# A decoder layer's last stage: eight pair sums moved from VectorE to GpSimd, and the norm's slopes made for two pairs at once

## What was changed

For pairs 0 to 7 GpSimd makes a second addition, of `early` and the summed rows, into `acc`; VectorE's addition for them goes, and `combine` waits for GpSimd. SyncE's fetches behind these pairs wait for GpSimd's second addition. `slopes` makes one reciprocal and one product for a whole pair, and for the pairs in the loop and the two behind it for two pairs at once. ScalarE takes the deviations of pairs 4 and 5 before it normalises either.

```diff
--- before.py
+++ after.py
@@ -2562,6 +2562,7 @@
         psh = k.ps("psh", [P, FB, SLOTS])
         w_in, w_ready, rows_gone = k.sem("w_in"), k.sem("w_ready"), k.sem("rows_gone")
         y_free, all_back, summed, marked = k.sem("y_free"), k.sem("all_back"), k.sem("summed"), k.sem("marked")
+        got_done, two_aside = k.sem("got_done"), k.sem("two_aside")
         got_in = [k.sem(f"got_in{n}") for n in range(NGB)]
         xT_ps, xa_done, xb_done, g_ready, u_ready, gated_done, hid_done, h_ps, a_done, b_done = (k.sem(n) for n in (
             "xT_ps", "xa_done", "xb_done", "g_ready", "u_ready", "gated_done", "hid_done", "h_ps", "a_done", "b_done"))
@@ -2607,7 +2608,10 @@
             for q in range(NPAIR):
                 if q + NGB < NPAIR:
 
-                    sp.wait_ge(two_done, q + 1)
+                    if q < ASIDE:
+                        sp.wait_ge(two_aside, q + 1)
+                    else:
+                        sp.wait_ge(two_done, q - ASIDE + 1)
                     fetch(q + NGB)
                 sp.wait_ge(norm_done, BT * (q + 1))
                 sp.dma_start(out_v[q], acc[:, BT * q:BT * q + BT, 0:H]).then_inc(stored, 16)
@@ -2660,7 +2664,13 @@
             pool.sem_inc(all_back, 1)
             for q in range(NPAIR):
                 pool.wait_ge(got_in[q % NGB], 16 * (q // NGB + 1))
-                pool.tensor_tensor(got[:, q % NGB, :, 0], got[:, q % NGB, :, 0], got[:, q % NGB, :, 1], ALU.add).then_inc(summed, 1)
+                if q >= ASIDE:
+                    pool.tensor_tensor(got[:, q % NGB, :, 0], got[:, q % NGB, :, 0], got[:, q % NGB, :, 1], ALU.add).then_inc(summed, 1)
+                    continue
+                pool.tensor_tensor(got[:, q % NGB, :, 0], got[:, q % NGB, :, 0], got[:, q % NGB, :, 1], ALU.add).then_inc(got_done, 1)
+                pool.wait_ge(got_done, q + 1)
+                pool.tensor_tensor(acc[:, BT * q:BT * q + BT, 0:H], early[:, BT * q:BT * q + BT], got[:, q % NGB, :, 0], ALU.add)\
+                    .then_inc(two_aside, 1)
             for n in range(NX):
                 pool.wait_ge(rows_in[n], 16 * len(range(n, NTILE, NX)))
 
@@ -2861,6 +2871,7 @@
                     normalise(q)
             for q in joined(SH2 - 1):
                 deviations(q)
+            for q in joined(SH2 - 1):
                 normalise(q)
             for q in range(JOINED, NPAIR):
                 deviations(q)
@@ -2900,11 +2911,13 @@
             def combine(q):
 
                 pair = acc[:, BT * q:BT * q + BT, 0:H]
-                dve.wait_ge(acc_done, BT * q + 2 * BT)
-                dve.wait_ge(summed, q + 1)
-                before = early[:, BT * q:BT * q + BT] if q < ASIDE else pair
-                dve.tensor_tensor(pair, before, got[:, q % NGB, :, 0], ALU.add).then_inc(two_done, 1)
-                dve.wait_ge(two_done, q + 1)
+                if q < ASIDE:
+                    dve.wait_ge(two_aside, q + 1)
+                else:
+                    dve.wait_ge(acc_done, BT * q + 2 * BT)
+                    dve.wait_ge(summed, q - ASIDE + 1)
+                    dve.tensor_tensor(pair, pair, got[:, q % NGB, :, 0], ALU.add).then_inc(two_done, 1)
+                    dve.wait_ge(two_done, q - ASIDE + 1)
                 for n in range(BT):
                     dve.bn_stats(stats[:, q % NST, n], acc[:, BT * q + n, 0:H]).then_inc(stats_done, 1)
                 if q >= NST:
@@ -2914,13 +2927,14 @@
                     dve.wait_ge(stats_done, BT * q + n + 1)
                     dve.bn_aggr(mv[:, q % NST, n], stats[:, q % NST, n]).then_inc(mv_done, 1)
 
-            def slopes(q):
-                dve.wait_ge(std_done, q + 1)
-                dve.reciprocal(rstd[:, q % NST], std[:, q % NST]).then_inc(rstd_done, 1)
-                dve.wait_ge(rstd_done, q + 1)
-                for n in range(BT):
-                    dve.scalar_tensor_tensor(out=lean[:, q % NST, n:n + 1], in0=mv[:, q % NST, n, 0:1], scalar=-1.0,
-                                             in1=rstd[:, q % NST, n:n + 1], op0=ALU.mult, op1=ALU.mult).then_inc(lean_done, 1)
+            def slopes(q, count=1):
+
+                at = slice(q % NST, q % NST + count)
+                dve.wait_ge(std_done, q + count)
+                dve.reciprocal(rstd[:, at], std[:, at]).then_inc(rstd_done, count)
+                dve.wait_ge(rstd_done, q + count)
+                dve.scalar_tensor_tensor(out=lean[:, at], in0=mv[:, at, :, 0], scalar=-1.0, in1=rstd[:, at], op0=ALU.mult, op1=ALU.mult)\
+                    .then_inc(lean_done, BT * count)
 
             dve.sem_inc(hid_done, 2)
             dve.sem_inc(acc_done, BT)
@@ -2960,13 +2974,12 @@
                 if c:
                     accumulate(BT * SH1 + NTILE + BT * (c - 1), SH1 + c - 1, acc)
                 shared_hidden(u + 1, (u + 1) % 2)
-                for q in joined(c - 1):
-                    slopes(q)
+                if c >= 2:
+                    slopes(PER * (c - 2), PER)
                 for q in joined(c):
                     combine(q)
             accumulate(BT * SH1 + NTILE + BT * (SH2 - 1), SHARED - 1, acc)
-            for q in joined(SH2 - 1):
-                slopes(q)
+            slopes(PER * (SH2 - 2), PER)
             for q in range(JOINED, NPAIR):
                 combine(q)
                 if q > JOINED:
```

## The program it belongs to

```python
scores = softmax(x @ gate_w)                     # 8 experts
topk_w, topk_idx = top_k(scores, 2); topk_w = topk_w / (sum(topk_w) + 1e-20)
for e in range(8):
    hid = silu(x @ w_gate[e]) * (x @ w_up[e])
    y = y + w_per_expert[:, e:e + 1] * (hid @ w_down[e])
shared = silu(x @ ws_gate) * (x @ ws_up) @ ws_down
x = layernorm(x + y + shared)                    # (v - mean) / sqrt(var + 1e-5), over the 256 values
```

## Baseline

| | before |
|---|---|
| time, median of 3 | 3071.28 us |
| time of the profiled execution | 3079.49 us |
| its span | 3077.8 us |
| TensorE matmul busy | 2756.7 us (90%) |
| VectorE busy | 2031.5 us (66%) |
| ScalarE busy | 1416.4 us (46%) |
| GpSimd busy | 1011.9 us (33%) |
| GpSimd waits for the fetched rows, 2994 to 3078 us | 46.0 us, 15 times |
| ScalarE's norm waits for VectorE's slopes, same stretch | 25.3 us, 14 times |
| VectorE waits for GpSimd's sum, same stretch | 5.9 us, 3 times |

### One profiled run, no edit

The page is one execution under the profiler, slowest core; times in us unless marked ns, Lnnn a source line. Parts: engine busy times, 40 slices in busy tenths (PEclk is TensorE's granted clock), DMA queues, the critical chain, the costliest instruction groups (busy, mean ns, idle before and its releaser), DMA issues. The chain is left out here.

```text
span 3077.8 us, 45957 instructions
## 1 busy us (share of the span) xinstructions
PE 2756.7 (90%) x14080; PEld 1779.4 (58%) x14081; DVE 2031.5 (66%) x3025; ACT 1416.4 (46%) x2492; POOL 1011.9 (33%) x1094
## 2 busy tenths in 40 slices
PE   7989999999999799999998999759889559999994
PEld 6754445544545345555555555447666439888893
DVE  4568877777777388787877987446656654333336
ACT  2216666666666544444444545324444322333334
POOL 5475550000000054343435454460000427233322
PEclk9979999999999999999999999869999769999997
DMA  6999987353542155555554553265554422313335
GB/s 224 314 256 299 250 252 105 56 71 52 73 58 35 35 132 152 151 146 167 142 156 141 141 136 94 90 146 93 102 92 92 135 87 95 132 55 135 135 123 166
DMA packets 245292, 409.13 MB, mean 133 GB/s; under 512 B 38847, under 2 KB 140839, under 8 KB 243815
## 3 DMA queue, kind: packets, MB, share of 16 engines
q1 hardware_dynamic: 171508, 242.74, 30.3%
q10 hardware_dynamic: 49299, 82.70, 12.9%
q0 software_dynamic: 24288, 81.23, 8.2%
HBM read 231.46 MB, written 175.12 MB: 132 GB/s over the span
## 5 line engine op out<-in xcount | busy, mean ns | idle before, releaser
L655 DVE TENSOR_REDUCE an_m<-an_psm 128x1 f32<-128x1024 f32 x512 | 604.2, 1219 | 170.7 <-PE an_psm L579 169.6
L635 ACT ACTIVATE an_probs<-an_pst 128x512 f32<-128x512 f32 x1024 | 533.3, 603 | 254.7 <-PE an_pst L606 254.1
L1408 ACT ACTIVATE wj_probs<-wj_pst 128x512 f32<-128x512 f32 x512 | 298.1, 596 | 350.8 <-PE wj_pst L1250 344.7
L1125 POOL TENSOR_TENSOR wj_sums<-wj_sums,wj_probs 128x512 f32<-128x512 f32 x192 | 266.1, 1386 | 317.9 <-ACT wj_probs L1408 314.8
L1439 DVE TENSOR_REDUCE wj_m<-wj_pm 128x1 f32<-128x512 f32 x512 | 323.8, 679 | 16.9 <-PE wj_pm L1225 16.5
L579 PE MATMUL an_psm<-an_ks,an_qs 127*128 127x512 f32 x768 | 264.4, 426 | 2.4 <-DVE an_m L655 2.2
L606 PE MATMUL an_pst<-an_qs,an_ks 128*128 128x512 f32 x768 | 251.4, 406 | 4.0 <-ACT an_probs L635 3.4
L1239 PE MATMUL wj_pacc<-wj_probs,wj_vs 128*64 128x512 f32 x1024 | 250.6, 610 | 2.8 <-ACT wj_probs L1408 2.8
L579 PEld LDWEIGHTS an_psm<-an_ks,an_qs 127*128 127x128 f32 x768 | 131.0, 190 | 174.1 <-issue 140.9
L591 PE MATMUL an_pacc<-an_probs,an_vs 128*32 128x512 f32 x1536 | 204.6, 604 | 8.5 <-ACT an_probs L635 8.2
L1250 PE MATMUL wj_pst<-wj_qs,wj_ks 128*128 128x512 f32 x512 | 203.9, 398 | 0.0
(11 more groups left out here) (418 smaller groups left out, 6004.3 us busy)
## 6 DMA issues: line engine op xcount, KB each, us to landing
ew_w<-scr_ws SPq DMA_DIRECT2D x10, 3072.0 KB, 13.5
scr_ws<-wide_pair POOLq DMA_DIRECT2D x27, 1024.0 KB, 6.0
an_qs<-scr_q SPq DMA_DIRECT2D x48, 256.0 KB, 11.9
an_ks<-scr_k SPq DMA_DIRECT2D x48, 256.0 KB, 13.6
ac_qs<-scr_xq ACTq DMA_DIRECT2D x48, 256.0 KB, 5.5
scr_xs<-an_blank POOLq DMA_DIRECT2D x18, 516.0 KB, 12.5
wj_qs<-scr_mq ACTq DMA_DIRECT2D x18, 512.0 KB, 4.9
wj_ks<-scr_mk ACTq DMA_DIRECT2D x18, 512.0 KB, 5.8
```

The lines of the kernel that those rows point to most:

```text
L635: act.activation(probs[:, s % 2, j], pst[:, (GH * s + j) % RING], ACT.Exp, scale=HD ** -0.5).then_inc(exp_done, 1)
L655: dve.tensor_reduce(m1[:, hq, col:col + 1], psm[:, n % 2], AX.XY, ALU.max).then_inc(mx_done, 1)
L1125: eng.tensor_tensor(sums[:, x % CPB, j], earlier, probs[:, s % RING, j], ALU.add).then_inc(sum_done[j], 1)
L1408: act.activation(probs[:, x % RING, j], pst[:, j], ACT.Exp, scale=BHD ** -0.5).then_inc(exp_done, 1)
```

## A guess before measuring

TensorE was taken to bound the stretch up to about 3036 us, then a round-trip chain of waits from fetch to next fetch. The terms 1.3 + 1.0 + 0.8 - 1.2 gave about 2 us slower: 3073 us, between 3069 and 3079.

## On the chip

Run time stayed within half a per cent, up by 0.22%.

The changed kernel took 3082.49 us, the median of 34 runs, and the kernel before 3075.68 us in as many runs beside it. The ratio is 1.0022 with a 95% interval of 1.0011 to 1.0033, so the change made the kernel slower by 6.8 us, between about 3.4 and 10.1 us. The profiled execution of the changed kernel took 3084.0 us. The median before had been 3071.28 us in 3 runs; with 34 it is 4.4 us higher.

The account below looks back on a forecast made before the run.

Parts of the forecast that it names:

- VectorE's holds in the loop: In the tail's shared blocks, GpSimd's additions hold one more split in the first, about 1 us, and one in the last, 0.8 us.
- The direction: Whole kernel: about 2 us slower, with a chance of 0.02 for slower by over 0.5%.
- a longer chain for pair 7: Behind the loop, GpSimd's second addition for pair 6 delays pair 7's sum by 0.6 us and its statistics by 1.3 us.
- merged slopes: Behind pair 7, they save a hold of about 1 us and some 0.2 us of small operations, 1.2 us together.
- The fetch of pair 9: In the tail, it comes forward as pair 5's slope no longer waits 1.34 us for ScalarE, but isn't on the chain.

## Afterwards

### Why the prediction missed

The forecast was 3073 us, between 3069 and 3079, and 3082.49 us were measured. Two steps failed. The term for VectorE's holds in the loop was too small, 1.8 us where the traces show 3.0, since it had no term for slopes held behind the splits. And the range stood on a base that was 4.4 us too low. A further 3.6 us of the difference between the kernels lie in no step that a trace shows.

Some words for what follows. The tail is the time from VectorE's product in the second unit of the first shared block behind the routed experts, c = 0, to the end of the span. It falls into two parts at the start of the norm of pair 2, behind the last split of the loop. First and third block are c = 1 and c = 3. A cast (`ha`, a tensor_copy) and a split (`hb`, a subtraction) cut each hidden value into an upper and a lower part for TensorE. An instruction is held where it runs beside one of GpSimd's and takes longer.

The main cause of the slowdown that the traces show is that VectorE is held while GpSimd adds. The change gives GpSimd twice as many additions, back to back, in the very stretches in which VectorE casts and splits the hidden values for the last matmuls. The tail grew from a mean of 74.5 us (two traces, 74.78 and 74.15) to 77.7 us (77.52 and 77.81), by 3.2 us. When only GpSimd's second additions were delayed until the block's last split was written, the tail was 74.37 us, and the kernel's time was 0.9992 of the kernel before (0.9977 to 1.0007). The splits that had taken 1.63 to 1.66 us took 0.69 us again.

**The direction was right: slower.** The forecast was 2 us slower, from more holds of VectorE and a longer chain for pair 7, less merged slopes. The kernel became 6.8 us slower (3.4 to 10.1), 0.22%, within the 0.5% that the forecast gave a chance of 0.96.

**The holds in the loop were the step that was sized too small.** The forecast had 1.0 us for the first block and 0.8 us for the last, 1.8 us in all. Up to the norm of pair 2 the change cost 2.7 us in one trace (35.56 against 32.88) and 3.35 us in the other (36.17 against 32.82), a mean of 3.0. The excess of the held rows adds up to it, each against what the same instruction takes undisturbed. In the first block the change's split, cast and split took 1.66, 1.38 and 1.63 us instead of 0.69, 0.43 and 0.69, 2.86 us too long, where before two casts of 1.45 and 1.40 us lost 1.99 us: 0.87 us more, and the block's last split ended 0.87 us later. The other pair of traces has 1.7 us more. In the third block a cast of 1.41 us and a split of 1.64 us were held (1.93 us) instead of one split (0.95 us): 0.98 us more, and 0.8 us in the other pair. So far the forecast's terms of 1.0 and 0.8 us hold, at a mean of 1.3 and 0.9 us, though it had named one split in each block, and it was casts as well. The term that it lacked came behind them: the slopes of pairs 2 and 3, a product of 0.16 us on the way to their norm, were held by the next addition and took 0.97 us, which made the norm another 0.83 us later in both pairs of traces. 1.3 + 0.9 + 0.8 is the 3.0.

**Why one addition more makes more than one hold.** Before, GpSimd waited for data between most sums, and VectorE's next instruction ran in that pause. With the sum and the addition of a pair less than 0.1 us apart, VectorE gets in only between two of them, so cast, split and slopes each wait for one. Whoever comes first goes on and the other waits: with the merged slopes alone a split began 0.04 us ahead of GpSimd's sum and took 0.69 us, and the sum took 1.79 us instead of 1.29 us.

The Trainium skill, page "SBUF — State Buffer", section "Who interferes with whom", says that VectorE instructions with two SBUF inputs, and casts in the modes that use two ports, contend with GpSimd instructions that read SBUF, that the loser waits for the whole instruction, and that an instruction with at most one SBUF input outside these modes doesn't contend. By that rule, the traces agree: splits and the slopes' product (two SBUF inputs) and casts were held, while the product with one input in PSUM took 0.67 us and the statistics 0.74 us for two in the midst of GpSimd's additions. That the cast runs in a mode with two ports isn't shown by a row; that it was held fits it.

**The chain of pairs 6 and 7 came out as forecast.** The forecast was 1.3 us later statistics of pair 7, nearly given back (1.2 us) by merged slopes that aren't held behind it. They were 1.15 us later in the trace, and the norm of pair 6, which waits for those slopes, began 12.55 us behind the norm of pair 2 instead of 12.47 us. From the norm of pair 2 to the end the change took 41.96 and 41.64 us, the kernel before 41.90 and 41.33 us: a difference of 0.2 us in the mean. With these two pairs left to VectorE and the other six on GpSimd, the stretch took 41.23 us and the tail 76.66 us, so that placing them on GpSimd costs up to about 0.6 us, by one trace. The fetch of pair 9 came forward by only 0.2 us (8.66 us behind the norm of pair 2 instead of 8.90), since it now waits for GpSimd's addition of pair 6, which ended at 3048.97 us; it isn't on the chain, as forecast.

**Merging the slopes isn't the cost in the tail.** GpSimd's additions alone, with the slopes as before, gave a tail of 78.24 us and a ratio of 1.0013 (0.9998 to 1.0027). The merged slopes alone gave 73.50 us and 1.0010 (0.999 to 1.003), an interval that doesn't exclude a few microseconds outside the tail.

**The range was placed on a base that was too low.** It ran from 3069 to 3079 us around a median of 3071.28 us out of 3 runs. Over 34 runs the same kernel's median was 3075.68 us, 4.4 us higher, and single runs went from 3066.75 to 3088.43 us. With the right base the forecast difference would have given 3077 to 3078 us, still under the 3082.49 us that were measured. The range moved up by 4.4 us, to 3073.4 to 3083.4, would have held them: on the right base the measured time would have been inside, despite the missing hold.

**What stays open.** The two traces of each kernel explain 3.2 us of a measured difference of 6.8 us (3.4 to 10.1); the repeated measurement of the change, 1.0020 (1.0002 to 1.0039), goes down to 0.6 us. With the second additions delayed the median lay 6.3 us under that of the change beside it, also more than the 3.2 us of the tail, but from 12 runs each. Whether something ahead of the tail adds a few microseconds isn't shown. Ahead of the tail the kernels have the same instructions. The start of the tail lay anywhere from 2983.5 to 3004.8 us in the eight traces, in no order that follows the kernels: the change itself had both 3004.8 and 2993.6 us. The stretch of the routed experts right before it, from the start of the first to that of the last gate matmul, took 343.7 to 344.0 us in all eight, so the spread arises ahead of it.

### What to carry to other kernels

Moving an elementwise addition from VectorE to an idle GpSimd took work from VectorE here and added holds on it: 0.69 us of VectorE's work per pair was given away for a GpSimd instruction of 1.3 us, and each cast or two-input SBUF instruction of VectorE that met one lost up to 1.1 us. Look at what VectorE runs in the same microseconds and whether that is on the critical path; here a wait that placed the same additions behind the last split took the cost out of the tail. And when a change is worth a few microseconds, compare the stretch in the traces from a common landmark, since single times of the kernel before lay up to 22 us apart.

### What was not expected of the hardware

How many instructions are held differs between two traces of the same kernel: the first block had three and four (2.9 and 3.6 us lost), where GpSimd's first sum, which waits for a fetch, began 7.29 and 6.72 us behind the start of the tail. Even a tiny instruction waits for the end of the addition that is under way: the slopes' product of 0.16 us took 0.97 us and ended at 3040.29 us, the addition at 3040.28 us. And GpSimd loses as well: its sum of 1.29 us took up to 1.79 us where VectorE had begun first.
